# High parts of the expert weights on ScalarE, their exchanges respaced, in a two-layer attention and expert kernel

## The chip, the core and the metric

One core of a Trainium2 chip runs the whole program. TensorE multiplies, VectorE, ScalarE and GpSimd work on 128 partitions at a time, SyncE issues transfers. Each engine takes its instructions in program order and waits at semaphores. The metric is the device time of one execution in microseconds; three executions of the kernel before took 1488.30, 1491.64 and 1493.28 us.

## What is computed

Eight batches of 256 tokens, 512 wide, pass through attention against a context, a ternary feed-forward layer, a second attention over channels, and a top-4 of 32 experts layer:

```python
x = x + xattn(layernorm(x), ctx, masks, Wq, bq, Wk, bk, Wv, bv, Wo, bo)   # 32 heads of 16, 8 key groups
x = x + ffn(layernorm(x), ternary(w1), ternary(w3), ternary(w2))          # hidden 1365
q = layernorm(x)
x = x + softmax(q.T @ ctx / sqrt(512), axis=ctx channels) applied to ctx  # 512 x 512 per batch
h = layernorm(x)                                                          # experts, 192 hidden
for gw, uw, dw, e in experts:                                             # E = 32, TOP_K = 4
    acc += w_tok[:, None] * ((silu(h @ gw.T) * (h @ uw.T)) @ dw.T)
x = x + acc
```

## The kernel before

Nearly all products are of float32 values split in two float16 parts, a high part (the value rounded) and a low part (what the rounding left). The program has three parts with barriers between them: preparation of the weights, the dense layers (`dense_layers`), and the experts' layer (`expert_layer`).

The dense part is a software pipeline over the batches, written out by hand for each engine: `step(b)` for b from -1 to 7. One pass works on batch b's feed-forward layer, channel attention and routing (the code calls this part `back`), on batch b + 1's attention scores and output (`c_too`), on batch b + 2's queries and keys (`d_too`, `e_too` for the loads and first layernorm of b + 3). The order of a pass on TensorE is: the up products w1 and w3 in six pairs of hidden tiles (the sixth has one tile), with the attention's first scores between them (L881, L775); the down products, high parts of g first, then low parts (L897); the turn of the row maxima (L782), the turn, keys and queries of b + 2; the channel scores (L845) among scores 0 to 15 (L794, L797); four groups of value products (L831, `pv`), the channel products (L855, L862); the turn of `xn` for the router (L734) between scores 11 and 12; the logits (L725 with `rw`); then the attention's output and the turn for the next up products. Scores u wait for exponential u - 2, since they share two pairs of banks.

What the other engines do for it: ScalarE writes tanh (L629), exponentials (L569, 16 a pass), and high parts (casts: L635 of g, L605 of turned operands, L610 of the rows, L619 of p). VectorE takes maxima of the scores (L1063), forms the gate product g (L1152, L1158), layernorm statistics and the like. GpSimd writes low parts (subtractions: L503 of g, L488 of rows, L523 of p, L436 and L515 of the context), takes the inverse square roots of all layernorms (L442: `rstd`, and `rstdf` for the first layernorm of b + 3), adds the bias `bo` to the residual (L447), and scatters a batch's rows to the experts' lists, eight indirect transfers (L481). VectorE's g for pair hp goes into a buffer of two, so from pair 2 on L1158 waits for the low part of pair hp - 2. VectorE's order in the middle is: channel softmax, `front_norm` of b + 3 (it needs `rstdf`), `context_high`, then the last layernorm LN4 of b (it needs `rstd`), on whose `xn` TensorE's turn L734 waits.

Beside all that, each pass splits eight chunks of expert weights (0 to 7; two buffers `w_raw` and `w_out`, even and odd). ScalarE's queue issues an exchange (`exchange_chunk(b, k)`): it waits until chunk k - 2 is split, stores it (L581) and loads chunk k in its place (L588, and L591 or two of L594). GpSimd splits a chunk (`split_chunk`) once it is loaded: a tiny addition (L463), three casts into the high part (L465), three subtractions into the low part (L469). Chunks 0, 1 and 2 are split behind the low parts of g of pairs 1, 3 and 4, chunks 3 and 4 ahead of the low parts of p, 5 and 6 behind the rows of LN4, 7 behind the next attention's last layernorm.

## Time and profile before

| | us |
|---|---|
| median of three executions | 1491.64 |
| lowest, highest | 1488.30, 1493.28 |
| profiled execution, whole time | 1496.14 |
| its span, first to last instruction | 1494.40 |
| TensorE busy (77% of the span) | 1151.8 |
| VectorE busy (57%) | 855.4 |
| GpSimd busy (51%) | 757.2 |
| ScalarE busy (31%) | 461.3 |
| TensorE's mean granted clock | 0.917 |

The busy times are sums over the whole program. The rows below are of single stretches of it: times are microseconds from the start of the span, a row of a timeline gives the start, the duration of the run of equal instructions, the engine, the line, and in brackets how long the engine had been idle and what ended that. A row by stretches gives the stretch, its length, the busy time of TensorE (and in parentheses its instructions), of its weight loads, VectorE, ScalarE and GpSimd, the mean granted clock, the mean busy share of the DMA engines and what they moved in GB/s. The granted clock is a share of TensorE's full clock, 2.4 GHz.

### The profile page before, as it was taken

What the parts mean: (1) busy time and instruction counts of PE and PEld (TensorE: products, weight loads), DVE (VectorE), ACT (ScalarE), POOL (GpSimd) and SP (SyncE); (2) the same over time, 40 slices, a digit from 0 to 9 for tenths busy, and PEclk for the clock granted to TensorE, in tenths of its full rate; (3) what the DMA queues carried; (4) which work ended last, traced back from release to release, by engine and by line L of the source; (5) the groups of instructions that cost most, each with busy time, mean ns of one, the idle gap of its engine ahead of it and who ended that gap; (6) DMA issues with size and microseconds to landing.
All of it is one profiled execution on the core that took longest, in us unless ns stands there. A gap on an engine that the chain in (4) does not pass through costs nothing. (4 is left out here: it accounts for less than half of the span.)

```text
span 1494.4 us, 25326 instructions
## 1 busy us (share of the span) xinstructions
PE 1151.8 (77%) x7838; PEld 669.9 (45%) x7839; DVE 855.4 (57%) x3185; ACT 461.3 (31%) x813; POOL 757.2 (51%) x939
## 2 busy tenths in 40 slices
PE   0248899888889889879889879850598899999980
PEld 0114464553563653653653633510354555555540
DVE  8754385764775865766765754443444454455542
ACT  5102316216216216216126115210132333333330
POOL 1510066576577576576575574766133444444440
PEclk9957999999999999999999889985799999999995
DMA  9161543943943944944844734545999999777769
GB/s 336 54 120 35 115 164 124 279 155 104 289 146 113 288 139 117 282 154 106 263 141 109 246 123 162 179 140 186 388 358 354 247 285 215 129 136 134 136 95 341
DMA packets 137203, 279.85 MB, mean 187 GB/s; under 512 B 15118, under 2 KB 50646, under 8 KB 136603
## 3 DMA queue, kind: packets, MB, share of 16 engines
q1 hardware_dynamic: 73738, 120.97, 27.4%
q10 hardware_dynamic: 44304, 115.09, 22.8%
q0 software_dynamic: 19072, 42.68, 14.5%
q8 instruction: 47, 0.77, 0.2%
q14 instruction: 42, 0.34, 0.1%
HBM read 174.75 MB, written 117.32 MB: 195 GB/s over the span
## 5 line engine op out<-in xcount | busy, mean ns | idle before, releaser
L1711 PE MATMUL bank<-ring,xT 128*128 x1140 | 217.6, 328 | 17.5 <-issue 15.6
L1063 DVE CUSTOM_DVE_ANT_0 probs<-bank,mask_q 128x256 f16<-128x256 f32 x512 | 189.7, 419 | 57.1 <-issue 55.3
L469 POOL TENSOR_TENSOR w_out<-w_raw,w_out 128x512 f16<-128x512 f32 (+1 forms) x192 | 187.7, 1005 | 5.2
L1632 POOL DMA_INDIRECT acc_dram<-y,index x95 | 148.2, 1560 | 30.2 <-issue 21.3
L775 PE MATMUL bank<-k_stack,q_stack 65*128 65x256 f16 x512 | 112.6, 306 | 60.5 <-DVE row_max L1063 38.2
L1711 PEld LDWEIGHTS bank<-ring,xT 128*128 128x128 f16 x1140 | 107.3, 97 | 100.7 <-issue 58.3
L569 ACT ACTIVATE probs<-bank 128x1024 f32<-128x1024 f32 x128 | 127.8, 1024 | 79.1 <-PE bank L797 78.8
L1631 POOL TENSOR_TENSOR last_nothing<-ones 1x1 f16<-1x1 f16 x95 | 18.8, 198 | 213.3 <-ACT y L1663 119.4
L442 POOL TENSOR_TENSOR rstd<-var_eps,neg_half 128x1 f32<-128x1 f32 x48 | 26.6, 554 | 185.3 <-DVE var_eps L1095 185.3
L1742 PE MATMUL bank<-ring,hT 128*128 x475 | 118.0, 379 | 0.5 <-DVE hT L1875 0.5
L794 PE MATMUL bank<-mask_k,ident 128*128 128x512 f16 x256 | 99.9, 390 | 16.0 <-DMA q_stack<-m_dram 10.8
L897 PE MATMUL bank<-w2t,shared 128*128 128x512 f16 x352 | 103.3, 422 | 8.0 <-POOL shared L503 5.8
L881 PE MATMUL bank<-xT,w1t 128*128 128x256 f16 x704 | 103.3, 296 | 3.6 <-ACT xT L605 3.5
L797 PE MATMUL bank<-q_stack,k_stack 68*128 68x512 f16 x256 | 99.6, 389 | 0.0
L775 PEld LDWEIGHTS bank<-k_stack,q_stack 65*128 65x128 f16 x512 | 46.8, 105 | 114.1 <-DVE row_max L1063 73.9
L465 POOL CAST w_out<-w_raw 128x512 f16<-128x512 f32 (+1 forms) x192 | 96.0, 531 | 0.0
L1875 DVE COPY hT<-bank 128x384 f16<-128x384 f16 x95 | 33.9, 357 | 104.2 <-PE bank L1732 102.9
L881 PE MATMUL bank<-xT,w3t 128*128 128x256 f16 x704 | 93.4, 278 | 0.0
L1663 ACT ACTIVATE y<-bank,gain 128x512 f32<-128x512 f32 x95 | 65.3, 687 | 71.7 <-PE bank L1742 41.0
L629 ACT ACTIVATE shared<-bank,half_s 128x512 f32<-128x512 f32 (+1 forms) x48 | 31.3, 652 | 175.3 <-PE bank L881 148.7
L1864 DVE TENSOR_TENSOR h<-silu,bank 128x192 f32<-128x192 f32 x95 | 33.6, 354 | 88.4 <-ACT silu L1653 88.4
L881 PEld LDWEIGHTS bank<-xT,w1t 128*128 128x128 f16 x704 | 70.9, 104 | 22.9 <-issue 5.2
(239 smaller groups left out, 2176.4 us busy)
## 6 DMA issues: line engine op xcount, KB each, us to landing
w_dram<-w_out ACTq DMA_DIRECT2D x66, 640.0 KB, 3.6
ring<-w_dram SPq DMA_DIRECT2D x32, 1280.0 KB, 11.0
x_rows<-xs_dram ACTq DMA_DIRECT2D x95, 264.0 KB, 3.7
w_raw<-gu ACTq DMA_DIRECT2D x64, 384.0 KB, 5.0
xs_dram<-zeros_dram SPq DMA_DIRECT2D x8, 1056.0 KB, 16.0
q_stack<-q_dram SPq DMA_DIRECT2D x32, 256.0 KB, 8.1
w_raw<-da ACTq DMA_DIRECT2D x32, 256.0 KB, 5.3
w_raw<-db ACTq DMA_DIRECT2D x64, 128.0 KB
```

What stands on the lines that cost most here:

```text
L465: ins = pool.tensor_copy(dst, src)
L469: ins = pool.tensor_tensor(dst, src, high, ALU.subtract)
L569: act.activation(probs[:, u % PROBS], bank[:, 2 * (u % 2):2 * (u % 2) + 2, :].rearrange("p a n -> p (a n)"), ACT.Exp, scale=1.0 / 4.0).the ...
L775: last = pe.matmul(bank[:, 6 + u % 2, r * SEQ:(r + 1) * SEQ], q_stack[0:ROWS_A, h, qt * P:(qt + 1) * P], k_stack[0:ROWS_A, g, :], start=Tr ...
L794: pe.matmul(out.rearrange("p (a n) -> p a n", a=2), ident16[:], mask_k[:, kt, :].unsqueeze(1).to_broadcast([P, 2, SEQ]), start=True, stop= ...
L797: last = pe.matmul(out, k_stack[0:ROWS_B, g, kt * P:(kt + 1) * P], q_stack[0:ROWS_B, h:h + 2, :].rearrange("k h q -> k (h q)"), start=Fals ...
L881: last = pe.matmul(bank[:, 2 * (hp % 2) + which, a * SEQ:(a + 1) * SEQ], w[:, ft, h0:h0 + P], xT16[:, part, ft, :], start=(ft == 0 and par ...
L897: last = pe.matmul(bank[:, 4 + tt, :], g16[:, part, ht, tt * P:(tt + 1) * P], w2t[:, ht, :], start=(ht == 0 and part == HI), stop=(ht == H ...
L1063: last = dve.tensor_tensor_reduce(out=biased_scores[:, 2 * (u % 2) + r], in0=bank[:, 6 + u % 2, r * SEQ:(r + 1) * SEQ], in1=mask_q[:, qt, ...
L1632: pool.indirect_dma_start(out=acc_dram[u % 2], out_offset=bass.IndirectOffsetOnAxis(ap=index[:, u], axis=0), in_=y32[:, u % XBUFS, :], in_ ...
L1711: last = pe.matmul(bank[:, 2 + u % 2, 0:GU], xT[:, u % XBUFS, lp, ft, :], columns(slot, ft // 2, rp, ft % 2 * GU, GU), start=(ft == 0 and ...
L1742: last = pe.matmul(bank[:, 6 + u % 2, :], hT[:, u % 2, left_, :], columns(slot, half, part, 2 * GU, DM), start=(j == 0), stop=(j == len(pr ...
```

## The change

Of each chunk, the high part is now written by ScalarE (`chunk_high`, three `act.copy`, which waits for the load and the store), and GpSimd only subtracts (`chunk_low`, which waits for the high part). The tiny addition L463 goes. Places in a pass:

| chunk | exchange before, now | high part now (ScalarE) | low part now (GpSimd) |
|---|---|---|---|
| 0 | behind, now ahead of, the operand of the next up products | after g's high part of pair 1 | behind g's low part of pair 1 |
| 1 | after g's high part of pair 0, the same | pair 3 | pair 3 |
| 2 | pair 3, the same | pair 5 | pair 5 (was 4) |
| 3 | pair 5, the same | ahead of exponential 0 | after the bias |
| 4 | ahead of the rows' high parts, now ahead of exponential 0 | after exponential 7 | behind the low parts of p (was ahead) |
| 5 | after the high parts of p, the same | after exponential 11 | behind the rows of LN4, the same |
| 6 | after exponential 9, the same | after the last raw copy | the same |
| 7 | behind the output's operand, now between exponentials 14 and 15 | behind the output's operand | the same |

The bias is added by GpSimd behind the rows of LN3 instead of between g's low parts of pairs 2 and 3.

```diff
-    SPLIT_AT = {1: 0, 3: 1, 4: 2}
+    LOW_AT = {1: 0, 3: 1, 5: 2}
     EXCHANGE_AT = {0: 1, 3: 2, 5: 3}
+    HIGH_AT = {1: 0, 3: 1, 5: 2}
...
+        def chunk_low(b, k):
+            pool.wait_ge(s["chunk_hi"], CHUNKS_STEP * b + k + 1)
+            for dst, src, high in zip(halves_out(k % 2, LO), halves_in(k % 2), halves_out(k % 2, HI)):
+                ins = pool.tensor_tensor(dst, src, high, ALU.subtract)
+            ins.then_inc(s["chunk_lo"], 1)
...
                 rows_low(b, LN3)
-                split_chunk(b, 3)
-                split_chunk(b, 4)
+                if c_too:
+                    add_bias(b + 1)
+                chunk_low(b, 3)
                 for et in range(FT):
                     pool.wait_ge(s["p_hi"], b * FT + et + 1)
...
+                chunk_low(b, 4)
...
+        def chunk_high(b, k):
+            u = k % 2
+            act.wait_ge(chunk_loaded[u], (4 * b + k // 2 + 1) * (32 if u == 0 else 48))
+            act.wait_ge(chunk_stored[u], (4 * b + k // 2 + 1) * 16)
+            for dst, src in zip(halves_out(u, HI), halves_in(u)):
+                ins = act.copy(dst, src)
+            ins.then_inc(s["chunk_hi"], 1)
...
             if c_too:
-                exponentials(c, (6, 7, 8, 9))
+                exponentials(c, (6, 7))
+            if back:
+                chunk_high(b, 4)
+            if c_too:
+                exponentials(c, (8, 9))
                 keep_raw(c, 0)
             if back:
                 exchange_chunk(b, 6)
             if c_too:
                 exponentials(c, (10, 11))
             if back:
+                chunk_high(b, 5)
                 rows_high(LN4, 0)
...
             if c_too:
-                exponentials(c, (14, 15))
+                exponentials(c, (14,))
+            if back:
+                exchange_chunk(b, 7)
+            if c_too:
+                exponentials(c, (15,))
                 keep_raw(c, 1)
+            if back:
+                chunk_high(b, 6)
+            if c_too:
                 high_part(c, T_ATTN_OUT, 6)
             if back:
-                exchange_chunk(b, 7)
-            if c_too:
+                chunk_high(b, 7)
+            if c_too:
+                exchange_chunk(c, 0)
                 high_part(c, T_FFN, 2)
-                exchange_chunk(c, 0)
```

GpSimd in the up stage of batch 1, before, from g's low part of pair 2 to that of pair 4 (L503; L447 is the bias, L515 the context's low part, `w_out<-w_raw` are the casts of chunk 1):

```order
L503 TENSOR_TENSOR shared<-shared 128x512
L447 TENSOR_TENSOR xres<-xres,bo_row 128x1024
L515 TENSOR_TENSOR ctx<-ctx_raw,ctx 128x1024
L503 TENSOR_TENSOR shared<-shared 128x512
L463 TENSOR_TENSOR pool_nothing<-ones 1x1
L465 CAST w_out<-w_raw 128x4x128
L465 CAST w_out<-w_raw 128x4x64
L465 CAST w_out<-w_raw 128x512
L469 TENSOR_TENSOR w_out<-w_raw,w_out 128x4x128
L469 TENSOR_TENSOR w_out<-w_raw,w_out 128x4x64
L469 TENSOR_TENSOR w_out<-w_raw,w_out 128x512
L503 TENSOR_TENSOR shared<-shared 128x512
```

The same place now, to g's low part of the last pair (L502; L468 subtracts chunk 1, L512 is the context's):

```order
L502 TENSOR_TENSOR shared<-shared 128x512
L512 TENSOR_TENSOR ctx<-ctx_raw,ctx 128x1024
L502 TENSOR_TENSOR shared<-shared 128x512
L468 TENSOR_TENSOR w_out<-w_raw,w_out 128x4x128
L468 TENSOR_TENSOR w_out<-w_raw,w_out 128x4x64
L468 TENSOR_TENSOR w_out<-w_raw,w_out 128x512
L502 TENSOR_TENSOR shared<-shared 128x512
L502 TENSOR_TENSOR shared<-shared 128x256
```

The bias and the casts are gone from between g's low parts, and chunk 2 no longer stands between the last two.

GpSimd in the middle stage before, from chunk 4's subtractions on (L523 the four low parts of p, L442 the inverse square roots, L436 the context of b + 3, L488 the rows):

```order
L469 TENSOR_TENSOR w_out<-w_raw,w_out 128x4x128
L469 TENSOR_TENSOR w_out<-w_raw,w_out 128x4x64
L469 TENSOR_TENSOR w_out<-w_raw,w_out 128x512
L523 TENSOR_TENSOR shared<-shared 128x512 x4
L442 TENSOR_TENSOR rstdf<-var_epsf,neg_half 128x1 x2
L436 TENSOR_TENSOR ctxT<-ctxT_raw,ctxT 128x1024
L442 TENSOR_TENSOR rstd<-var_eps,neg_half 128x1 x2
L488 TENSOR_TENSOR xs_row<-xn,xs_row 128x512 x2
```

The same place now, from chunk 3's subtractions on:

```order
L468 TENSOR_TENSOR w_out<-w_raw,w_out 128x4x128
L468 TENSOR_TENSOR w_out<-w_raw,w_out 128x4x64
L468 TENSOR_TENSOR w_out<-w_raw,w_out 128x512
L521 TENSOR_TENSOR shared<-shared 128x512 x4
L468 TENSOR_TENSOR w_out<-w_raw,w_out 128x4x128
L468 TENSOR_TENSOR w_out<-w_raw,w_out 128x4x64
L468 TENSOR_TENSOR w_out<-w_raw,w_out 128x512
L456 TENSOR_TENSOR rstdf<-var_epsf,neg_half 128x1 x2
L450 TENSOR_TENSOR ctxT<-ctxT_raw,ctxT 128x1024
L456 TENSOR_TENSOR rstd<-var_eps,neg_half 128x1 x2
L487 TENSOR_TENSOR xs_row<-xn,xs_row 128x512 x2
```

Chunk 4's three subtractions stand between the low parts of p and the square roots of b + 3's first layernorm.

ScalarE in the middle stage now, from chunk 5's exchange (L580, L596, L602) on (L568 are exponentials 6 to 9, L589 the casts of chunk 4, L574 the raw copy); before, four exponentials stood in one row there:

```order
L580 DMA w_dram<-w_out 128x2560
L596 DMA w_raw<-gu 128x768
L602 DMA w_raw<-db 64x512 x2
L568 ACTIVATE probs<-bank 128x1024 x2
L589 CAST w_out<-w_raw 128x4x128
L589 CAST w_out<-w_raw 128x4x64
L589 CAST w_out<-w_raw 128x512
L568 ACTIVATE probs<-bank 128x1024 x2
L574 COPY shared<-bank 128x1024
```

The high part that GpSimd's subtraction of chunk 4 needs stands behind exponential 7.

## Rows read from the trace of the kernel before

**Rows 1.** Costliest groups: busy us, mean ns, idle before

```profile
L469 POOL TENSOR_TENSOR w_out<-w_raw,w_out 128x512 f16<-128x512 f32 (+1 forms) x192 | 187.7, 1005 | 5.2
...
L465 POOL CAST w_out<-w_raw 128x512 f16<-128x512 f32 (+1 forms) x192 | 96.0, 531 | 0.0
```

**Rows 2.** Us, busy PE, PEld, DVE, ACT, POOL, clock, DMA; batches 0-6

```profile
177.95:218.47 40.52, 38.72 (x285) 27.30 (x286) 34.04 (x177) 7.25 (x13) 24.60 (x29) 0.96 0.55 195
279.74:326.69 46.95, 40.61 (x284) 27.95 (x285) 34.86 (x184) 7.19 (x13) 37.02 (x45) 0.93 0.66 247
391.33:437.89 46.56, 41.96 (x285) 28.72 (x286) 34.87 (x184) 7.19 (x13) 36.76 (x45) 0.88 0.65 242
499.31:546.74 47.43, 41.26 (x285) 28.28 (x286) 34.87 (x184) 7.19 (x13) 36.60 (x45) 0.90 0.64 238
609.50:657.07 47.57, 41.34 (x285) 28.41 (x285) 34.78 (x184) 7.18 (x13) 36.80 (x45) 0.91 0.65 240
719.95:768.93 48.98, 41.52 (x284) 28.43 (x285) 34.86 (x184) 7.30 (x13) 37.10 (x45) 0.90 0.62 222
830.23:879.16 48.93, 43.34 (x285) 29.60 (x285) 34.83 (x184) 7.30 (x13) 37.13 (x45) 0.87 0.66 236
```

**Rows 3.** Line 503 (low part of g): who waited for it, us, times

```profile
  DVE shared L1158: 33.3, 19
```

**Rows 4.** TensorE in time, down products of batch 7: start, us

```profile
967.38 4.49 PE L897 MATMUL bank<-w2t,shared 128*128 128x512 f16 x20 [1.60 <-ACT shared L635]
...
977.28 5.30 PE L897 MATMUL bank<-w2t,shared 128*128 128x512 f16 x12 [4.58 <-POOL shared L503]
```

**Rows 5.** GpSimd in time, batch 3, middle stage

```profile
571.73 1.15 POOL L523 TENSOR_TENSOR shared<-shared 128x512 f16<-128x512 f32 x1 [0.74 <-ACT shared L619]
572.84 0.55 POOL L442 TENSOR_TENSOR rstdf<-var_epsf,neg_half 128x1 f32<-128x1 f32 x1
```

**Rows 6.** VectorE in time, same place

```profile
573.43 0.55 DVE L1011 TENSOR_SCALAR xin<-xin,momentsf,rstdf 128x512 f32<-128x512 f32 x1 [3.32 <-POOL rstdf L442]
```

**Rows 7.** ScalarE in time, batch 3

```profile
575.38 1.02 ACT L569 ACTIVATE probs<-bank 128x1024 f32<-128x1024 f32 x1 [1.58 <-PE bank L797]
577.98 1.94 ACT L569 ACTIVATE probs<-bank 128x1024 f32<-128x1024 f32 x2 [1.58 <-PE bank L797]
...
583.20 1.94 ACT L569 ACTIVATE probs<-bank 128x1024 f32<-128x1024 f32 x2 [1.51 <-PE bank L797]
585.02 1.14 ACT L610 CAST xs_row<-xn 128x512 f16<-128x512 f32 x2
...
590.68 1.94 ACT L569 ACTIVATE probs<-bank 128x1024 f32<-128x1024 f32 x2
```

**Rows 8.** TensorE in time, batch 3, and one turn of batch 7

```profile
582.45 1.09 PE L734 MATMUL bank<-ident,xn 128*128 128x128 f32 x8
...
588.94 0.76 PE L725 MATMUL bank<-rw,xT 128*128 128x32 f16 x24 [0.79 <-DVE xT L1122]
...
592.67 1.92 PE L831 MATMUL bank<-probs,v_ones 128*32 128x512 f32 x16 [1.22 <-ACT probs L569]
...
1009.93 1.97 PE L734 MATMUL bank<-ident,xn 128*128 128x128 f32 x8 [5.39 <-DVE xn L1100]
```

**Rows 9.** Batch 5: exponential 7, deviation of last layernorm

```profile
796.97 1.02 ACT L569 ACTIVATE probs<-bank 128x1024 f32<-128x1024 f32 x1 [1.58 <-PE bank L797]
...
799.68 0.56 POOL L442 TENSOR_TENSOR rstd<-var_eps,neg_half 128x1 f32<-128x1 f32 x1 [5.21 <-DVE var_eps L1095]
```

**Rows 10.** Chunk 7's exchange in batch 3, and GpSimd's wait for it

```profile
598.62 0.33 ACTq L581 DMA_DIRECT2D w_dram<-w_out  x1
...
599.47 1.13 ACTq L594 DMA_DIRECT2D w_raw<-db  x2
...
614.87 0.19 POOL L463 TENSOR_TENSOR pool_nothing<-ones 1x1 f16<-1x1 f16 x1 [7.47 <-DMA w_raw<-db]
```

**Rows 11.** By stretches, the end of batch 3's pass: last DMA share, GB/s

```profile
595.50:605.50 10.00, 8.01 (x47) 4.15 (x45) 7.58 (x22) 1.25 (x3) 2.22 (x3) 1.00 1.25 105
```

More of the change, by code:

```diff
@@ L303, in wait_apart, with halves_in, halves_out @@
         dve.memset(nothing[:, 0:1], 0.0)
+    def halves_in(u):
+        gu_raw = w_raw[:, u, 0:2 * GU].rearrange("p (t n) -> p t n", t=2)
+        return (gu_raw[:, :, 0:2 * P].rearrange("p t (m n) -> p t m n", m=2),
+                gu_raw[:, :, 2 * P:].rearrange("p t (m n) -> p t m n", m=2), w_raw[:, u, 2 * GU:])
+    def halves_out(u, part):
+        gu_out = w_out[:, u, part, 0:2 * GU].rearrange("p (t m n) -> p t m n", t=2, m=2)
+        return gu_out[:, :, :, 0:P], gu_out[:, :, :, P:INTER], w_out[:, u, part, 2 * GU:]
     def all_steps(step):
@@ L508, in step @@
                         scatter_rows(b - 1, 1)
-                    if hp in SPLIT_AT:
-                        split_chunk(b, SPLIT_AT[hp])
+                    if hp in LOW_AT:
+                        chunk_low(b, LOW_AT[hp])
                     if hp == 2:
-                        if c_too:
-                            add_bias(b + 1)
                         pool.wait_ge(s["ctx_hi"], b + 1)
@@ L532, in step @@
                 rows_low(b, LN4)
-                split_chunk(b, 5)
-                split_chunk(b, 6)
+                chunk_low(b, 5)
+                chunk_low(b, 6)
             if c_too:
@@ L537, in step @@
             if back:
-                split_chunk(b, 7)
+                chunk_low(b, 7)
         pool.wait_ge(s["started"], 1)
@@ L638, in step @@
                             exchange_chunk(b, EXCHANGE_AT[j])
+                        if j in HIGH_AT:
+                            chunk_high(b, HIGH_AT[j])
             if d_too:
@@ L642, in step @@
             if back:
-                exchange_chunk(b, 4)
                 if b > 0:
@@ L653, in step @@
                 queries_high(d, (2, 3))
+            if back:
+                exchange_chunk(b, 4)
+                chunk_high(b, 3)
             if c_too:
@@ L706, in step @@
             if c_too:
+                exponentials(c, (15,))
+                keep_raw(c, 1)
+            if back:
+                chunk_high(b, 6)
+            if c_too:
+                high_part(c, T_ATTN_OUT, 6)
+            if back:
+                chunk_high(b, 7)
+            if c_too:
+                exchange_chunk(c, 0)
                 high_part(c, T_FFN, 2)
-                exchange_chunk(c, 0)
         front_high(0)
```

20 lines of the change are left out of this document (removed).

## The prediction

> **What bounds the kernel now.** The expert part runs after a barrier and is not touched, so I read the dense part only: nine passes, of which a middle one takes some 110 us (batch 4 to batch 5: 719.95 less 609.50 [rows 2]). I looked first at the busy time by stretches, one stretch for each batch from TensorE's first w1 product to its transpose of the row maxima [rows 2]. Batch 0 needs 40.52 us for it, batches 1 to 6 need 46.56 to 48.98. TensorE has the same work in all seven; what differs is GpSimd, busy 24.60 us in batch 0, which has no scatter, and 36.60 to 37.13 in the others. Then who waits for GpSimd there: VectorE's gate product waits for the low part of g two pairs earlier, 33.3 us in 19 waits [rows 3]. TensorE in turn waits for VectorE's row maxima. So in this stage GpSimd's queue is too long and sets the pace. From the row maxima to the end of the pass it is different: TensorE waits little, and what it waits for is a chain through VectorE, GpSimd and ScalarE, one small step after another [rows 5 to 9].
>
> **The gain: GpSimd in the up stage.** A chunk costs it 1.50 us of casts and 2.93 us of subtractions (96.0 and 187.7 us over 64 chunks) [rows 1]. Between the first w1 product and the last low part of g it loses the casts of three chunks (4.5), the subtraction of chunk 2, which now follows the last g (2.9), and the bias: 7.4 us and an addition over 1024 columns, most of what the eight scatters put on top of batch 0 (37.02 less 24.60 us busy). So I expect of batches 1 to 6 what batch 0 shows. The sum of [rows 2] over them is 286.4 us, six times 40.52 is 243.1: 43 us. Bounds: nothing would be gained if VectorE or TensorE were the limit by themselves, and batch 0 speaks against that; 45 if batch 0's own small waits go too. ScalarE gets the casts, but is busy 7.2 to 7.3 us of 47 there. One place is tight, the exchange and the cast ahead of the tanh of the last pair; I take 2 us off for it: 41. Batch 7 has no scores to compute and waits 1.60 us for ScalarE and 4.58 us for GpSimd; its last 12 down products then take 5.30 us where 20 took 4.49 just before (2.7 us too many) [rows 4]. I count 8 of these 8.9. **Gain 49 us**, between 36 and 54.
>
> **Loss one: the square roots behind chunk 4.** In the middle stage GpSimd used to subtract chunk 4 ahead of the four low parts of p. Now it does so behind them and ahead of the deviations of the front (rstdf) and of the last layernorm (rstd), and before it can, it waits for chunk 4's high part, which ScalarE writes only after the exponentials 6 and 7. In batch 3: exponential 7 begins at 575.38 and ends at about 576.3; three casts follow (two of 512 columns take 1.14 us, the one of 256 is put at 0.3: 1.45) [rows 7] to 577.8; the subtraction of 2.93 ends at 580.7. The deviation now begins at 572.84, right behind the last low part of p [rows 5]. It would be 7.9 us late. VectorE already waits for it 3.32 us [rows 6], in program order ahead of everything it does for the last layernorm, and TensorE turns xn at 582.45 directly behind scores 10 and 11 [rows 8]; it would turn it at 590.4. Of this 0.9 us comes back, since exponentials 10 and 11 are done by then and 12 needn't queue: 7.0 us. But TensorE has then stood still for 8 us, and its clock will be at the lower level: the same turn at 0.5 took 1.97 us instead of 1.09 [rows 8], and the scores and value products behind it likewise, until the clock rises. The turn alone loses 0.9; two 512-column scores and eight value products follow it at once and would lose about as much, so I take 1.7 more: 8.7. The front's deviation stands there in batches 0 to 4 only: 5 x 8.7 = **43.5 us**, from 5 x 7.0 = 35 to 5 x 10.5 = 52.
>
> In batches 5 and 6 only the last layernorm's deviation stands behind it. Batch 5: exponential 7 at 796.97, so the subtraction ends at 802.4 against 799.68 [rows 9], 2.7 late; what then counts is ScalarE, where the casts of chunk 5 stand between exponential 11 and the high parts of the rows, which now follow it without a gap (583.20 + 1.94, then 585.02) [rows 7], and all up to the logits' operand comes behind them. That is 1.5 us each, **3 us**. In batches 0 to 4 these casts are hidden in the longer wait. The casts of chunk 4 themselves fit the 1.58 us that ScalarE idles before exponential 8 [rows 7], those of chunk 3 the wait for the first scores, those of chunk 6 under TensorE's transposes of the attention: nothing.
>
> **Loss two: an exchange ahead of the last exponential.** Chunk 7's exchange is issued between exponentials 14 and 15. Before, it stood behind the copies for the output product, in a gap. Its four issues take from 598.62 to 600.60 [rows 10], 2.0 us, and start while exponential 14 runs (1.94 for two) [rows 7]. So exponential 15 ends 1.2 us later, and TensorE's last value products already wait 1.22 us for it [rows 8]: 7 batches x 1.2 = **8.4 us** (7 to 10.5).
>
> **Loss three: the load of chunk 7.** Its casts now stand on ScalarE ahead of the operand of the next up product. Exchanged from 598.62 on, the chunk was there at 614.87 [rows 10], 16 us later, since the 16 DMA engines are full with small packets (1.25 at 105 GB/s) [rows 11]. Brought forward by 7 us it has some 15 us until ScalarE needs it, and the first two find the engines half idle. I take 0.5 us a batch, **3.5 us**, from nothing to 2.5 each (17). The tail of batch 7 comes out even: its exchange of chunk 7 goes out earlier, its last layernorm later.
>
> **The sum.** -49 + 43.5 + 3 + 8.4 + 3.5 = +9.4 us. The profiled execution took 1496.14 us, 1.74 more than its span; it lies 4.5 above the median of 1491.64. Against its own time the changed kernel would take 1505.5, as a median 1501.
>
> A rule of the skill bears on loss three. The 595.5 to 605.5 stretch moves 105 GB/s with every engine busy [rows 11], and the queue of ScalarE gets little of it. The Trainium skill, "DMA: Bandwidth & Descriptors", Queues, rings and completion order, says that each DMA engine goes round the queues it has work for, a packet at a time. By that rule chunk 7, moved into the loads of q_stack, takes its share at once, lands early and delays q_stack instead. By the row its landing stays late. By the rule loss three would be the wait for q_stack, by the row that of the casts; no row here separates them, and both stay in the bounds.
>
> **The rivals.** (1) *The late square root is made up behind TensorE's turn*, at the chain from there to the logits, 6.5 us in batch 3 (582.45 to 588.94) [rows 8]: ScalarE has exponentials 10 and 11 and chunk 5's casts behind it by then and needs to wait for nothing. From 6.8 us lost a batch downwards the kernel is not slower: 49 - 14.9 for the other losses is 34, over 5 batches. For it speaks that most of those 6.5 us are ScalarE's queue; against it, that TensorE's own turn, scores and value products still take nearly 5 of them, at full clock. If half of the 7.9 comes back it costs 4.0 a batch: 20 instead of 43.5, 1478 us, faster. (2) *Chunk 7's load stops ScalarE* ahead of the up product, 4 us more in each of 7 batches: 1501 + 28 = 1529. For it: the 16 us of [rows 10]; against: the earlier start. (3) *Half the gain fails* because VectorE, busy 34.8 of 47 us [rows 2], can't follow: +22, 1523. (4) *The edits change nothing that counts*, waits merely swap places: 1492.
>
> **How the numbers follow.** A measurement of this kernel tells about 0.3% (4.5 us) from no change. Forecast 0.62 (of it faster 0.02, same 0.13, slower 0.47), rival 1 0.14, rival 2 0.12, rival 3 0.08, rival 4 0.04. Faster 0.16, same 0.17, slower 0.67. The forecast's own range by its bounds is 1484 to 1522; taking in rivals 2 and 3 gives 1482 to 1530 and leaves out rival 1.
>
> **What would show it.** Right: stretches of 40 to 42 us in [rows 2] with no wait for the low part of g; in batches 0 to 4 an idle time of about 8 us before TensorE turns xn, a GpSimd wait of 5 us for ScalarE ahead of chunk 4's subtraction, and VectorE waiting some 11 us for rstdf; from the logits' products to the next w1 product 1 to 3 us more than the 20.6 of batch 3 (588.94 to 609.50) [rows 2, 8]. In batches 5 and 6 a wait of 2 us there instead of 8. Wrong: a turn of xn without that wait, stretches of 44 us or more in batches 1 to 6, or ScalarE idle for a DMA ahead of chunk 7's casts.

## The result, and the profile after

The changed kernel takes 1527.34 us in the median of four runs (1523.89 to 1529.55), beside 1492.46 of the kernel before (four runs, 1488.30 to 1494.24). The ratio is 1.0235, with a 95% interval of 1.0215 to 1.0255: slower by 34.9 us. The forecast was 1501.

The profiled execution of the changed kernel took 1523.89 us, with a span of 1522.1, so the two traces differ by 27.7 us and the medians by 34.9. The 7.2 between them are no work that the traces show: the profiled run of before lay above its median (1496.14 and 1492.46) and that of after below its own (1523.89 and 1527.34). All that follows is accounted against the 27.7.

I cut both traces at the same three points of TensorE in every pass: the first w1 product, the transpose of the row maxima, and the first product for the logits. Each stretch is the difference of two starts (us):

| stretch, batches | before | after | change, all passes |
|---|---|---|---|
| up stage, w1 product to maxima, 1 to 6 (mean) | 47.7 | 40.1 | -45.6; -0.6 in batch 0 |
| middle stage, maxima to logits, 0 to 4 (mean) | 42.2 | 51.5 | +46.5 |
| the same, 5 and 6 (mean) | 40.7 | 44.0 | +6.7 |
| logits to the next w1 product, 0 to 6 (mean) | 20.6 | 24.8 | +29.4 |
| batch 7, w1 product to logits | 72.2 | 64.0 | -8.2 |

With 0.7 us less ahead of the first w1 product, and nothing behind the last logits, this is +27.5 of the 27.7.

**The up stage.** The same seven stretches as in [rows 2] (us; busy of PE, PEld, DVE, ACT, POOL with counts; clock, DMA share, GB/s):

```profile
177.25:217.20 39.95, 38.22 (x285) 27.23 (x285) 34.30 (x177) 11.47 (x22) 17.19 (x16) 0.97 0.50 165
292.51:332.37 39.86, 38.60 (x285) 27.41 (x285) 35.13 (x184) 11.47 (x22) 25.96 (x26) 0.96 0.65 229
407.42:447.83 40.41, 39.15 (x285) 27.78 (x285) 34.77 (x184) 11.48 (x22) 25.64 (x26) 0.95 0.66 234
523.31:564.15 40.84, 39.23 (x284) 27.80 (x285) 35.12 (x184) 11.53 (x22) 25.64 (x26) 0.94 0.64 229
639.56:679.94 40.38, 39.13 (x285) 27.77 (x285) 35.11 (x184) 11.47 (x22) 25.62 (x26) 0.95 0.66 229
760.14:800.00 39.86, 38.60 (x285) 27.41 (x285) 35.12 (x184) 11.47 (x22) 25.89 (x26) 0.96 0.62 217
866.70:906.18 39.48, 38.23 (x284) 27.24 (x285) 35.11 (x184) 11.47 (x22) 25.84 (x26) 0.97 0.62 218
```

All are now as long as batch 0's. In batches 1 to 6 GpSimd is busy 25.6 to 26.0 us, where it was 36.6 to 37.1, and ScalarE 11.5 where it was 7.2. Who waited for the low part of g answers to [rows 3]: 33.3 us in 19 waits have become

```profile
  DVE shared L1182: 0.2, 1
```

The groups of the chunks on the page answer to [rows 1]. The casts are ScalarE's, and GpSimd now waits for them:

```profile
L468 POOL TENSOR_TENSOR w_out<-w_raw,w_out 128x512 f16<-128x512 f32 (+1 forms) x192 | 190.8, 1021 | 165.6 <-ACT w_out L589 165.6
...
L589 ACT CAST w_out<-w_raw 128x512 f16<-128x512 f32 (+1 forms) x192 | 92.4, 548 | 51.8 <-issue 48.6
```

**The middle stage, batch 3.** GpSimd, then VectorE, ScalarE and TensorE in time (start, length, engine, line, operation, what it waited for):

```profile
588.62 1.15 POOL L521 TENSOR_TENSOR shared<-shared 128x512 f16<-128x512 f32 x1 [0.75 <-ACT shared L627]
594.70 2.91 POOL L468 TENSOR_TENSOR w_out<-w_raw,w_out 128x512 f16<-128x512 f32 x3 [4.93 <-ACT w_out L589]
597.57 0.55 POOL L456 TENSOR_TENSOR rstdf<-var_epsf,neg_half 128x1 f32<-128x1 f32 x1
...
605.98 0.55 POOL L456 TENSOR_TENSOR rstd<-var_eps,neg_half 128x1 f32<-128x1 f32 x1 [1.74 <-DVE var_eps L1119]
606.50 1.15 POOL L487 TENSOR_TENSOR xs_row<-xn,xs_row 128x512 f16<-128x512 f32 x1
```

```profile
598.15 0.55 DVE L1035 TENSOR_SCALAR xin<-xin,momentsf,rstdf 128x512 f32<-128x512 f32 x1 [11.15 <-POOL rstdf L456]
...
606.57 1.36 DVE L1124 TENSOR_SCALAR xn<-res,moments,rstd 128x512 f32<-128x512 f32 x1 [0.67 <-POOL rstd L456]
```

```profile
592.27 1.02 ACT L568 ACTIVATE probs<-bank 128x1024 f32<-128x1024 f32 x1 [1.58 <-PE bank L821]
593.19 1.43 ACT L589 CAST w_out<-w_raw 128x512 f16<-128x512 f32 x3
594.87 1.94 ACT L568 ACTIVATE probs<-bank 128x1024 f32<-128x1024 f32 x2 [0.24 <-PE bank L821]
```

```profile
607.99 1.97 PE L758 MATMUL bank<-ident,xn 128*128 128x128 f32 x8 [8.64 <-DVE xn L1124]
...
615.08 0.76 PE L749 MATMUL bank<-rw,xT 128*128 128x32 f16 x24
...
620.52 3.32 PE L855 MATMUL bank<-probs,v_ones 128*32 128x512 f32 x16 [2.94 <-ACT probs L568]
```

Chunk 4's subtraction waits 4.93 us for ScalarE's casts behind exponential 7, and the deviation of the front begins behind it, at 597.57, 7.80 us after the last low part of p has ended (588.62 + 1.15). VectorE waits 11.15 us for it, where [rows 6] had 3.32, and TensorE stands 8.64 us ahead of the turn of xn, which then takes 1.97 us instead of 1.09 [rows 8]. From the maxima on, the turn comes 8.1 us later than before (43.8 us behind them for 35.7), and 0.8 of it is VectorE's second normalisation in the rows above, 1.36 us where 0.55 is usual; from the turn to the logits it is 0.6 more (7.1 us for 6.5).

**Behind the logits.** The same batch, from the logits at 615.08 to the next w1 product at 639.56. ScalarE's exponentials 14 and 15 with chunk 7's exchange between them, then the second normalisation of LN2 on VectorE and GpSimd's subtraction of chunk 7:

```profile
616.81 1.02 ACT L568 ACTIVATE probs<-bank 128x1024 f32<-128x1024 f32 x1
616.83 0.33 ACTq L580 DMA_DIRECT2D w_dram<-w_out  x1
617.20 0.46 ACTq L596 DMA_DIRECT2D w_raw<-gu  x1
617.68 1.66 ACTq L602 DMA_DIRECT2D w_raw<-db  x2
619.44 1.02 ACT L568 ACTIVATE probs<-bank 128x1024 f32<-128x1024 f32 x1 [1.61 <-issue]
```

```profile
636.68 1.37 DVE L1124 TENSOR_SCALAR xn<-res,moments,rstd 128x512 f32<-128x512 f32 x1 [0.67 <-POOL rstd L456]
```

```profile
636.09 0.55 POOL L456 TENSOR_TENSOR rstd<-var_eps,neg_half 128x1 f32<-128x1 f32 x1 [2.40 <-DVE var_eps L1119]
636.61 3.08 POOL L468 TENSOR_TENSOR w_out<-w_raw,w_out 128x512 f16<-128x512 f32 x3
```

These 24.5 us were 20.6. Three things make the difference in batch 3. The last value products start 5.44 us behind the logits (615.08 to 620.52), where it was 3.73 [rows 8]: 1.71 us, nearly the 1.61 ("issue") that ScalarE stood still for its own four DMA issues. They then take 3.32 us instead of 1.92: 1.40. And a normalisation takes 1.37 us that takes 0.55 elsewhere: 0.82. Together 3.93 of 3.92. Over the seven passes the first comes to 12.4 us. The second comes to 10.5, and the products behind add 1.8 in the three passes whose clock stayed at the lower level: the value products ran at a granted clock of 0.50 to 0.64 in all seven, behind idle times of 2.9 to 3.3 us, and at 1.00 in all seven of the kernel before, behind 1.22. The third comes to 4.4 and not to seven times 0.82, since in batch 6 the kernel before had a long one of its own, 1.85 us. Together they are 29.1 of the 29.4.

**Batches 4 and 6** lose 12.4 and 5.5 us in the middle stage, batches 0 to 3 8.5 in the mean and batch 5 1.2. Their first scores wait for the stacked maxima, first before and then now, batch 4 and then batch 6:

```profile
670.57 0.39 PE L794 MATMUL bank<-mask_k,ident 128*128 128x512 f16 x1 [2.73 <-DMA q_stack<-m_dram]
```

```profile
694.72 0.39 PE L818 MATMUL bank<-mask_k,ident 128*128 128x512 f16 x1 [4.02 <-DMA q_stack<-m_dram]
```

```profile
889.96 0.61 PE L794 MATMUL bank<-mask_k,ident 128*128 128x512 f16 x1 [0.25 <-DMA q_stack<-m_dram]
```

```profile
919.88 0.39 PE L818 MATMUL bank<-mask_k,ident 128*128 128x512 f16 x1 [3.15 <-DMA q_stack<-m_dram]
```

The wait itself is not new, it grew by 1.3 and 2.9 us. In batches 1, 2, 3 and 5 it is 0.79 to 1.24 us in the change and was 1.15 to 2.56, so that batch 4's first score comes 14.8 us behind the maxima and batch 3's 12.0.

### The profile page after: what moved, and what is told of

Read it like the earlier page. It is cut to its first block and busy times, and to the rows that moved or that the text cites. A ratio compares the mean times of both kernels' runs of the same rounds, so it can differ in the third digit from the quotient of the medians.

```text
span 1522.1 us, 25262 instructions
## 1 busy us (share of the span) xinstructions
PE 1155.6 (76%) x7838; PEld 674.1 (44%) x7839; DVE 844.2 (55%) x3185; ACT 550.7 (36%) x1005; POOL 656.6 (43%) x683
## 3 DMA queue, kind: packets, MB, share of 16 engines
q0 software_dynamic: 19072, 42.68, 14.1%
## 5 line engine op out<-in xcount | busy, mean ns | idle before, releaser
L468 POOL TENSOR_TENSOR w_out<-w_raw,w_out 128x512 f16<-128x512 f32 (+1 forms) x192 | 190.8, 1021 | 165.6 <-ACT w_out L589 165.6
L1087 DVE CUSTOM_DVE_ANT_0 probs<-bank,mask_q 128x256 f16<-128x256 f32 x512 | 189.2, 419 | 40.5 <-issue 38.2
L568 ACT ACTIVATE probs<-bank 128x1024 f32<-128x1024 f32 x128 | 128.6, 1024 | 86.1 <-PE bank L821 74.1
L799 PE MATMUL bank<-k_stack,q_stack 65*128 65x256 f16 x512 | 108.1, 296 | 33.2 <-DMA q_stack<-q_dram 19.3
L589 ACT CAST w_out<-w_raw 128x512 f16<-128x512 f32 (+1 forms) x192 | 92.4, 548 | 51.8 <-issue 48.6
L1655 POOL TENSOR_TENSOR last_nothing<-ones 1x1 f16<-1x1 f16 x95 | 18.3, 192 | 213.6 <-ACT y L1687 117.2
L758 PE MATMUL bank<-ident,xn 128*128 128x128 f32 x192 | 37.0, 337 | 84.4 <-DVE xn L1124 80.8
L855 PE MATMUL bank<-probs,v_ones 128*32 128x512 f32 x512 | 75.4, 715 | 22.1 <-ACT probs L568 22.1
L921 PE MATMUL bank<-w2t,shared 128*128 128x512 f16 x352 | 89.1, 379 | 0.5 <-ACT shared L643 0.4
L1677 ACT ACTIVATE silu<-bank 128x192 f32<-128x192 f32 x95 | 31.4, 330 | 139.4 <-PE bank L1735 124.9
## 6 DMA issues: line engine op xcount, KB each, us to landing
xs_dram<-zeros_dram SPq DMA_DIRECT2D x8, 1056.0 KB, 16.5
```

The source lines that it names most:

```text
L468: ins = pool.tensor_tensor(dst, src, high, ALU.subtract)
L568: act.activation(probs[:, u % PROBS], bank[:, 2 * (u % 2):2 * (u % 2) + 2, :].rearrange("p a n -> p (a n)"), ACT.Exp, scale=1.0 / 4.0).the ...
L589: ins = act.copy(dst, src)
L799: last = pe.matmul(bank[:, 6 + u % 2, r * SEQ:(r + 1) * SEQ], q_stack[0:ROWS_A, h, qt * P:(qt + 1) * P], k_stack[0:ROWS_A, g, :], start=Tr ...
L921: last = pe.matmul(bank[:, 4 + tt, :], g16[:, part, ht, tt * P:(tt + 1) * P], w2t[:, ht, :], start=(ht == 0 and part == HI), stop=(ht == H ...
L1087: last = dve.tensor_tensor_reduce(out=biased_scores[:, 2 * (u % 2) + r], in0=bank[:, 6 + u % 2, r * SEQ:(r + 1) * SEQ], in1=mask_q[:, qt, ...
```

## Experiments

All times are medians, each with the kernel before measured on the same chip; "less" and "more" are against the change's 1527.3 unless another kernel is named, and the intervals of the ratios reach 3 to 7 us to either side. "Middle" is the stretch from the maxima to the logits, "late" that from the logits to the next w1 product, "up" the mean of batches 1 to 6.

| kernel | us | ratio to before, 95% | up | middle, 0 to 3 | middle, 4 | late |
|---|---|---|---|---|---|---|
| before | 1492.5 | | 47.7 | 42.1 | 42.6 | 20.6 |
| the change | 1527.3 | 1.0215 to 1.0255 | 40.1 | 50.6 | 55.0 | 24.8 |
| e1_low4 | 1505.4 | 1.0027 to 1.0095 | 39.9 | 41.3 | 48.4 | 28.5 |
| e2_exch7 | 1507.8 | 1.0062 to 1.0158 | 40.4 | 50.5 | 57.6 | 21.5 |
| e3_high7 | 1525.0 | 1.0173 to 1.0266 | 40.6 | 50.9 | 52.3 | 23.7 |
| e10_exch4 | 1519.1 | 1.0137 to 1.0209 | 40.0 | 50.8 | 51.5 | 24.9 |
| e7_both | 1478.9 | 0.9868 to 0.9940 | 40.3 | 41.3 | 47.1 | 24.0 |
| e12_three | 1471.2 | 0.9841 to 0.9895 | 40.4 | 41.6 | 42.5 | 24.0 |
| e8_bias | 1476.5 | 0.9843 to 0.9913 | 45.0 | 41.5 | 45.7 | 20.7 |
| e6_upcasts | 1457.2 | 0.9709 to 0.9804 | 42.0 | 43.0 | 44.6 | 20.6 |
| e9_pair4 | 1463.5 | 0.9753 to 0.9827 | 41.2 | 43.6 | 44.6 | 20.6 |
| e11_best | 1447.6 | 0.9682 to 0.9727 | 41.3 | 41.9 | 42.3 | 20.6 |

### The square root behind chunk 4

```diff
 # GpSimd
                                        ALU.subtract).then_inc(s["p_lo"], 1)
-                chunk_low(b, 4)
...
                 rows_low(b, LN4)
+                chunk_low(b, 4)
                 chunk_low(b, 5)
 # ScalarE
                 keep_raw(c, 0)
-            if back:
-                exchange_chunk(b, 6)
...
                 high_part(b, T_ROUTER, 4)
+                exchange_chunk(b, 6)
```

> The changed kernel with chunk 4's low halves moved on GpSimd from behind p's low parts to behind LN4's rows, so that the deviations of the front and of LN4 no longer stand behind them, and chunk 6's exchange moved on ScalarE behind the router's high part, since it waits for those low halves. Theory A (the late square root of the front costs what the middle stage lost): from the row maxima's turn to the logits the five stretches of batches 0 to 4, 50 to 55 us in the changed kernel, fall back to 41 to 44, so 5 x 8.7 = 43 us less, 1484 us. Rival B (the square root's delay only hides a transfer, the stacked queries or chunk loads, or the lower granted clock that the stage has anyway): under 15 us less, 1512 or more. Theory C, beside A: what is left over the kernel before lies behind the logits, 29 us over seven batches, and stays.

1505.4 us, 22 less (26 by the ratios). The middle stage of batches 0 to 3 fell from 50.6 to 41.3: theory A's 8.7 a batch is shown in full (9.3). The 0.8 us by which it is below the kernel before can be the exchange of chunk 6, which the same edit takes from ahead of exponential 10. Batch 4 kept 48.4, with a wait of 6.0 us for the maxima. But the late stretch grew from 24.8 to 28.5 us and gave back 3.7 in each of seven batches. The trace says why: my place for chunk 6's exchange was a bad one.

```profile
586.94 1.08 ACT L613 CAST xT<-bank 128x512 f16<-128x512 f32 x2
590.84 0.33 ACTq L580 DMA_DIRECT2D w_dram<-w_out  x1
591.21 0.45 ACTq L596 DMA_DIRECT2D w_raw<-gu  x1
591.68 0.97 ACTq L599 DMA_DIRECT2D w_raw<-da  x1
592.75 1.02 ACT L568 ACTIVATE probs<-bank 128x1024 f32<-128x1024 f32 x1 [4.74 <-issue]
```

The exchange waits for chunk 4's low halves until 590.84, and exponential 13 behind it for 4.74 us. An exchange that stands ahead of an exponential holds it, by its own issues and by what it waits for. That is the same mistake as the one in the change, made once more.

### The exchange ahead of exponential 15

```diff
-                exponentials(c, (14,))
+                exponentials(c, (14, 15))
             if back:
                 exchange_chunk(b, 7)
             if c_too:
-                exponentials(c, (15,))
                 keep_raw(c, 1)
```

> The changed kernel with one pair of steps swapped on ScalarE: the exponential of unit 15 goes ahead of chunk 7's exchange, whose DMA issues then fall into ScalarE's wait for the last product with the probabilities. Theory A (the exchange holds the exponential for its issue, 1.61 us in the trace, and TensorE, idle for 2.9 us, then runs that product at the lower clock, 3.32 instead of 1.92 us): 1.7 + 1.4 = 3.1 us per batch, seven batches, 22 us less, 1505. Rival B (the product's clock is set by the longer idle time ahead of the router's turn): 1.7 us per batch alone, 12 less, 1515. Rival C (chunk 7's load, now issued 5 us later, makes ScalarE wait ahead of the FFN's high part): no gain or a loss, 1527 or more.

1507.8 us, 19.5 less, and the late stretch fell by 3.3 us to 21.5: theory A. The last value products are back at the length and the wait of the kernel before, in batch 3 as in the other six:

```profile
607.39 1.92 PE L854 MATMUL bank<-probs,v_ones 128*32 128x512 f32 x16 [1.22 <-ACT probs L568]
```

Chunk 7's load cost nothing although it was issued later (rival C). The granted clock of these products is 1.00 in all seven passes again, although the idle time of 8.6 us ahead of the turn is still there, so rival B falls: in these passes the lower clock came with the exchange ahead of exponential 15 and went with it. A short wait can meet the lower clock for another reason, though. e7_both, below, waits 1.17 us ahead of these products in its batches 2 and 3, and they take 1.92 us in one and 3.58 in the other:

```profile
476.15 1.92 PE L855 MATMUL bank<-probs,v_ones 128*32 128x512 f32 x16 [1.17 <-ACT probs L568]
...
579.25 0.77 PE L749 MATMUL bank<-rw,xT 128*128 128x32 f16 x24 [1.51 <-DVE xT L1146]
...
582.18 0.63 PE L821 MATMUL bank<-q_stack,k_stack 68*128 68x512 f16 x1
583.99 3.58 PE L855 MATMUL bank<-probs,v_ones 128*32 128x512 f32 x16 [1.17 <-ACT probs L568]
```

In its batch 3 the clock had fallen before that wait: the granted clock is 0.5 from 580.5 on, the scores ahead of the wait take 0.63 us each instead of 0.38, and what stands ahead of them is an idle time of 1.51 us before the logits, where the kernel before had 0.79 [rows 8]. So the 1.17 us just ahead of the products did not set their level there.

### GpSimd beside VectorE's normalisation

```diff
             if c_too:
                 high_part(c, T_ATTN_OUT, 6)
-            if back:
-                chunk_high(b, 7)
             if c_too:
                 exchange_chunk(c, 0)
                 high_part(c, T_FFN, 2)
+            if back:
+                chunk_high(b, 7)
```

> The changed kernel with chunk 7's high halves moved on ScalarE behind the FFN's high part, so that GpSimd's low halves of chunk 7 no longer lie beside VectorE's second normalisation of LN2. Theory A (VectorE is slowed by GpSimd's halves: that normalisation takes 1.37 us in the changed kernel and 0.55 in the kernel before): 0.8 us per batch, 7 batches, 5.6 us less, 1521.5. Rival B (the scatter behind the low halves of chunk 7, now about 3 us later, holds the low parts of g in the up stage): 1 to 3 us per batch, 7 to 20 us more, 1534 to 1547.

1525.0 us: 2.4 less, within what the two can be told apart by. The stage says more: the late stretch fell from 24.8 to 23.7, a little more than theory A's 0.8, and the normalisation is short again:

```profile
638.20 0.55 DVE L1124 TENSOR_SCALAR xn<-res,moments,rstd 128x512 f32<-128x512 f32 x1 [0.67 <-POOL rstd L456]
```

The up stage gave 0.5 us a batch of it back, which fits rival B in kind, at a fraction of its price.

### Chunk 4's exchange among the maxima's transfers

```diff
             if back:
+                exchange_chunk(b, 4)
                 if b > 0:
...
             if back:
-                exchange_chunk(b, 4)
                 chunk_high(b, 3)
```

> The changed kernel with chunk 4's exchange back ahead of LN3's rows, where the kernel before has it, 8 us earlier. Theory A (in batches 4 and 6 the scores wait 4.02 and 3.15 us for the stacked maxima, since chunk 4's transfers are now issued together with theirs): the stretch from the row maxima's turn to the router's falls by 4 us in batch 4 and 3 in batch 6, the others stay: 7 us less, 1520. Theory D, beside it (chunk 4 lands earlier but its high halves stand where they stood, so nothing else moves). Rival B (the wait for the stacked maxima has another cause, such as the next batch's inputs): under 2 us.

1519.1 us, 8.3 less: theory A. Middle stages fell from 55.0 to 51.5 in batch 4 and from 45.9 to 40.9 in batch 6, and the others moved by 0.5 us at most. In the change, the DMA queues of SyncE and ScalarE begin to issue all of this within 1.1 us in batch 4, SyncE's the two loads of the stacked maxima, 24 KB each, and ScalarE's a store of 640 KB and loads of the same size:

```profile
688.82 0.64 SPq L390 DMA_DIRECT2D q_stack<-m_dram  x2
```

```profile
689.02 0.33 ACTq L580 DMA_DIRECT2D w_dram<-w_out  x1
...
689.39 0.44 ACTq L596 DMA_DIRECT2D w_raw<-gu  x1
689.87 0.97 ACTq L599 DMA_DIRECT2D w_raw<-da  x1
```

The exchange begins 0.2 us behind the first of the maxima's loads here and in batch 6 0.5 us ahead of it, but 1.2 us behind it in batches 0 to 3 and 5: that is what sets these two batches apart. In e10_exch4 the exchange begins at 682.03 and the load of the stacked maxima at 690.24, 8.2 us behind it. A wait of 2.19 us is left there, less than the 2.73 of the kernel before, and in batch 6 none:

```profile
693.79 0.39 PE L818 MATMUL bank<-mask_k,ident 128*128 128x512 f16 x1 [2.19 <-DMA q_stack<-m_dram]
```

### All losses undone

e7_both is e1_low4 with both exchanges, of chunks 6 and 7, behind exponential 15; e12_three adds e10_exch4's edit.

```diff
                 high_part(b, T_ROUTER, 4)
-                exchange_chunk(b, 6)
...
-                exponentials(c, (14,))
+                exponentials(c, (14, 15))
+            if back:
+                exchange_chunk(b, 6)
+            if c_too:
+                keep_raw(c, 1)
             if back:
                 exchange_chunk(b, 7)
             if c_too:
-                exponentials(c, (15,))
-                keep_raw(c, 1)
+                high_part(c, T_ATTN_OUT, 6)
             if back:
                 chunk_high(b, 6)
             if c_too:
-                high_part(c, T_ATTN_OUT, 6)
+                high_part(c, T_FFN, 2)
             if back:
                 chunk_high(b, 7)
             if c_too:
                 exchange_chunk(c, 0)
-                high_part(c, T_FFN, 2)
```

> The changed kernel with chunk 4's low halves behind LN4's rows as before in e1_low4, and no exchange between two exponentials: chunk 6's and chunk 7's exchanges both go behind the exponential of unit 15, and the high halves of 6 and 7 behind the high parts of the attention's output and of the FFN's operand. Theory A (the two losses are separate and add up, and what e1_low4 gave back behind the logits was its misplaced exchange, 4.74 us of ScalarE): middle stage as in e1_low4 (35 us), stretch behind the logits 21.5 us as in e2_exch7 or 20.3 as in the kernel before; 1527 - 41 - 22, 1464 us. Rival B (six chunks in the second half of a batch need their place on ScalarE wherever they stand, so that a later step pays): the stretch behind the logits stays at 24 us or more, 1480 to 1490.

> e7_both with chunk 4's exchange back ahead of LN3's rows as in e10_exch4: the changed kernel's division of the work (all high halves on ScalarE) with all three losses undone. Theory A (the losses add up): 8 us less than 1479, 1471, still above e11_best's 1444 by what the second half's high halves and exchanges cost ScalarE behind the logits. Rival B (with the square root on time the earlier load of chunk 4 collides with the stacked queries): no gain, 1479.

1478.9 and 1471.2 us. The middle stage adds up as theory A has it, and e12_three came where it was expected. The late stretch did not: 24.0 us in both, not 21.5 or 20.3, which is rival B's number. The stretch is some 24 us over seven passes longer than before in e12_three, and 14.1 of them are not ScalarE's place but a transfer. TensorE's first product of the next up stage waits for the next queries in 5 of the 7 passes, the longest time 5.2 us:

```profile
PE bank L905 <- DMA q_stack<-q_dram: 14.1, 5, 5.2
```

```profile
600.77 1.44 PE L905 MATMUL bank<-xT,w1t 128*128 128x256 f16 x6 [5.18 <-DMA q_stack<-q_dram]
```

In four passes the last value products also start 0.7 to 1.6 us later behind the logits, and in two of these they run at the lower clock (1.5 and 1.7 us more). The rest isn't divided up.

Two exchanges 3 us apart put some 2.5 MB on ScalarE's queue (twice a store of 640 KB and loads of as much) while SyncE's brings the stacked queries. Here the Trainium skill, "DMA: Bandwidth & Descriptors", Queues, rings and completion order, says that each DMA engine serves the queues in turn, a packet at a time. By that an exchange moved into the queries' loads makes these late, and the trace of e12_three agrees: their transfers took 12.4 us in the median where they took 8.1 in the kernel before. The exchange is not spared either, as ScalarE waits 0.6 to 2.1 us for a load of chunk 6 in 5 of the 7 passes. In the changed kernel the queries took 9.6 us in the median, and no w1 product waited for them.

### What of the change is worth something

```diff
 # e8_bias: the kernel before, and
                     if hp == 2:
-                        if c_too:
-                            add_bias(b + 1)
...
                 rows_low(b, LN3)
+                if c_too:
+                    add_bias(b + 1)
```

> The kernel before with one step of the change alone: the bias is added behind LN3's rows instead of behind pair 2. Theory A (in batches 1 to 6 the up stage ends with GpSimd's work, so each us taken off it there is a us of the stage; in the middle stage the step's 2.35 us fit into 0.3 + 0.3 + 1.6 + 0.7 us that GpSimd waits there ahead of the front's square root): 2.35 us in 7 batches, 16 less, 1476. Rival B (the waits in the middle stage are no slack, since the channels' low product is what ends the stage): 1 to 2 us per batch given back, 1486. Rival C (the up stage ends with the row maxima on VectorE and not with GpSimd): up stretches stay at 47 us, 1493.

1476.5 us, 16.5 less than the kernel before: theory A to the microsecond, by sums that partly offset each other. The up stage fell by 2.7 us a batch, and the middle stage of batches 0 to 3 did not grow (41.5 and 42.1). That of batch 4 did, by 3.1 us, in which the granted clock was 0.93 where it had been 1.00; what lowered it there isn't shown. GpSimd's waits there are slack for work of its own; what the change put behind them was a wait for another engine.

```diff
 # e6_upcasts: the kernel before, and
-    SPLIT_AT = {1: 0, 3: 1, 4: 2}
+    SPLIT_AT = {1: 0, 3: 1, 5: 2}
+    HIGH_AT = {1: 0, 3: 1, 5: 2}
...
                     if hp in SPLIT_AT:
-                        split_chunk(b, SPLIT_AT[hp])
+                        chunk_low(b, SPLIT_AT[hp])
                     if hp == 2:
-                        if c_too:
-                            add_bias(b + 1)
...
                         if j in EXCHANGE_AT:
                             exchange_chunk(b, EXCHANGE_AT[j])
+                        if j in HIGH_AT:
+                            chunk_high(b, HIGH_AT[j])
...
                 inverse_deviation(b, LN4)
+                if c_too:
+                    add_bias(b + 1)
                 rows_low(b, LN4)
```

> The kernel before with only the up stage of the change: the high halves of chunks 0, 1 and 2 written by ScalarE (chunk 2's behind pair 5), chunks 3 to 7 left whole on GpSimd where they were, all exchanges where they were, and the bias added behind LN4's deviations. Theory A (the gain in the up stage, 46 us over batches 1 to 6 and 8 in batch 7, needs only this, and the losses come from chunks 4 to 7): 1492.5 less 54, 1438; chunk 2's low halves and the later exchange of chunk 4 may give back 1 us per batch, 1445. Rival B (with chunk 2 in pair 5 everything behind is late by its 4 us, as GpSimd has 0.3 us to spare ahead of p's low parts): 3 to 4 us per batch given back, 1465. Rival C (the up stage's gain is only time moved, and TensorE's lower clock takes it back): about 1490.

1457.2 us, 36 less than the kernel before, not 54. The up stage is 42.0, somewhat longer than in the change, and the middle stage of batches 0 to 3 is 43.0 where e8_bias had 41.5. The first suspicion was the late chunk 2:

```diff
-    SPLIT_AT = {1: 0, 3: 1, 5: 2}
-    HIGH_AT = {1: 0, 3: 1, 5: 2}
+    SPLIT_AT = {1: 0, 3: 1, 4: 2}
+    HIGH_AT = {1: 0, 3: 1, 4: 2}
```

> e6_upcasts with chunk 2's two halves back behind pair 4. Theory A (e6_upcasts lost 1.8 us per batch between the row maxima's turn and the router's, since chunk 2 in pair 5 puts off its store and the loads behind it): the stretch goes back from 37.3 to 35.5 us and the up stage stays at 41 to 42: 12 us less than 1457, 1445. Rival B (the up stage needs pair 4 free of the 2.9 us): up stretches go back to 43 us, 1457 or more.

1463.5 us, no better, with a middle stage of 43.6: theory A fell. The trace of e6_upcasts names another cause, the place that I had picked for the bias. GpSimd, VectorE and TensorE in batch 3:

```profile
566.60 2.34 POOL L459 TENSOR_TENSOR xres<-xres,bo_row 128x1024 f32<-128x1024 f32 x1
```

```profile
566.66 2.56 DVE L1130 TENSOR_SCALAR xn<-res,moments,rstd 128x512 f32<-128x512 f32 x1 [0.67 <-POOL rstd L454]
```

```profile
569.28 0.98 PE L764 MATMUL bank<-ident,xn 128*128 128x128 f32 x7 [2.00 <-DVE xn L1130]
```

VectorE's normalisation, 0.55 us by itself, begins 0.06 us behind the bias step and ends 0.28 us behind it: it did nothing until that was done. Moving the bias alone tests it:

```diff
                 rows_low(b, LN3)
+                if c_too:
+                    add_bias(b + 1)
...
                 inverse_deviation(b, LN4)
-                if c_too:
-                    add_bias(b + 1)
```

> e6_upcasts with the bias behind LN3's rows, where the changed kernel and e8_bias have it, instead of behind LN4's deviations. In e6_upcasts VectorE's second normalisation of LN4 took 2.56 us instead of 0.55, beginning with GpSimd's bias step (566.66 and 566.60) and ending with it (569.2 and 568.9), and TensorE waited 2.00 us ahead of the router's turn. Theory A (a normalisation of VectorE that begins beside a long GpSimd operation lasts until that one ends): the turn's wait goes, the stretch from the row maxima's turn to the router's falls from 37.3 to 35.5, 1.9 us in 7 batches, 13 less than 1457, 1444. Rival B (the 2.35 us of bias, moved ahead of chunks 3 and 4, now push the front's square root, since GpSimd casts these chunks itself and chunk 2 is behind pair 5): 1.5 to 2 us per batch given back, 1457.

1447.6 us over five rounds, 0.9704 of the kernel before (0.9682 to 0.9727): 42.6 us faster (1490.21 beside it), 9.6 better than e6_upcasts by the medians and 8 by the ratios, and within 4 us of what theory A gave. The wait of 2.00 us is gone and the normalisation is back at 0.55. The middle stage of batches 0 to 3 fell by 1.1 us for the 1.9 expected, and the up stage by 0.7:

```profile
562.27 0.55 DVE L1130 TENSOR_SCALAR xn<-res,moments,rstd 128x512 f32<-128x512 f32 x1 [0.67 <-POOL rstd L454]
```

This version beats both kernels. It takes from the change only the up stage: three of eight chunks cast by ScalarE, chunk 2 behind the last pair, the bias in the middle stage.

## Why the prediction was wrong

Its direction was right, and the cause that it named first is the largest one. The size was not: the trace moved by 27.7 us where the sum said 9.4, and of the 34.9 between the medians 7.2 lie in where the two profiled runs fell.

- **What bounds the kernel, and the gain.** Right: 54.4 us where 49 were counted. The 2 us for a tight place at the last pair's tanh were not needed (40.1 in the mean, batch 0 had 40.5), and batch 7 gained 8.2 for 8.
- **Loss one, the square roots.** Right in place and sequence, and in total: 8.5 us a batch in batches 0 to 3 for 8.7, and e1_low4 brought 9.3 back. That it fits this well is in part luck. 0.8 of it is VectorE's normalisation of 1.36 us, which the sum didn't have, and the time after the turn grew by 0.6 us where 1.7 for the clock less 0.9 won back were put. The five middle stages lost 46.5 us for 43.5, some 4 of them in batch 4 alone, by the maxima. Rival 1 (made up behind the turn) didn't come true: the chain from the turn to the logits took 7.1 us in batch 3, not less than 6.5.
- **Loss two, the step that failed.** The prediction put it: "exponential 15 ends 1.2 us later", 7 x 1.2 = 8.4, and at most 10.5. It lets the four issues run beside exponential 14, and the delay is then what sticks out behind it. The place was right, and that overlap too (616.83 beside 616.81), but the issues took 2.5 us there (616.83 to 619.34) for the 2.0 of [rows 10], and ScalarE stood still for 1.61; TensorE's products came 12.4 us later over seven passes. And the term lacks the clock altogether: the products behind the wait cost 12.3 us more at the lower level. That is 24.7 us for 8.4; e2_exch7 gave 3.3 a batch back in this stretch, 23.3 in all. A wait on TensorE was priced at the wait alone here, though the same sum had counted the clock behind the long wait in loss one.
- **Loss three** was right that something of chunk 7's halves reaches the next up product, and wrong in what. ScalarE waited for the load in none of the seven passes, nor TensorE for the queries. Their price of 0.8 us in each of six passes came by VectorE's normalisation, which stood still for GpSimd's subtraction: 4.4 us over all where 3.5 were put. Rival 2, the load that stops ScalarE, would have given the right total, 1529, by a wait that isn't in the trace.
- **Left out altogether:** chunk 4's exchange meets the transfers of the row maxima. The prediction followed where its casts and its subtraction went, and not its three DMA issues, which the edit moved 7.9 us later in batch 4: 8.3 us by e10_exch4, in batches 4 and 6 alone.

Losses two and three came to 29.4 for 11.9, 17.5 of the 18.3 that the trace has over the sum. The middle stages' excess (46.5 for 43.5, 6.7 for 3, chunk 4's exchange above all) and the larger gain (54.4 for 49) nearly offset each other. The range was narrower than the terms' own bounds, too: added up, these give 1483 to 1538, and 1522 leaves out the 17 of loss three.

The signs that the prediction named came out so. Right: up stretches of 40 to 42 us (39.5 to 40.8 in all seven), no wait for the low part of g (0.2 us in one), GpSimd's wait of 5 us (4.93), VectorE's of 11 (11.15), TensorE's of 8 (8.64; 1.70 in batches 5 and 6 for 2). Missed: 1 to 3 us more behind the logits, which were 3.9 in batch 3.

What would have shown it ahead: the prediction's own row of exponential 15's wait [rows 8] says that nothing can be put ahead of it for free, and the 2.0 us of issues stood in [rows 10].

## What to carry to other kernels

Work that is moved to an idle engine has three prices: the wait of its old engine for it (here a subtraction queued ahead of a square root, 9 us a batch), what it puts ahead of that engine's own critical step, and its DMA issues, which belong behind the last critical step before a natural wait, and not two exchanges together there (e12_three). Move only what stands in the stage that the old engine bounds: the casts of 3 chunks and the bias brought 43 us, and with the other 5 chunks' casts and three exchanges moved too it was a loss of 35, or with the orders mended a gain of 19 (e12_three). Work of the engine itself can fit into its waits for next to nothing, as the bias did behind LN3's rows (behind LN4's deviations it cost TensorE a wait of 2.0 us a batch); work that waits for another engine doesn't.

## What the runs showed of the hardware

VectorE's normalisation (one fp32 operand in SBUF, written to SBUF, 0.55 us) didn't run beside a GpSimd operation that began first: it took 1.36 beside one of 1.15 us (606.57 and 606.50 in the changed kernel), 2.56 beside one of 2.34, and ended 0.28 us behind either. What stood behind the square root in GpSimd's queue set how long the normalisation took. By the Trainium skill, "SBUF — State Buffer", SBUF: two separate sides, the two engines share a pair of ports, and of a GpSimd operation and a VectorE operation in a two-port mode the one that starts first holds it for its whole instruction; the trace agrees, in both lengths. Since it is GpSimd's square root that releases the normalisation, what stood next in GpSimd's queue without a wait of its own began just ahead of it, and the second normalisation of LN2 took 1.37 us in all seven passes of the changed kernel.

ScalarE stands still for its DMA issues: 1.61 us beside an exchange of four issues, where nothing else held it. And TensorE's last value products ran at either clock (1.92 or 3.58 us) behind the same wait of 1.17 us: behind it the clock was what it had been ahead of it, 0.5 from 580.5 on in the slower case, while the waits of 2.9 us and more in the changed kernel had the lower level behind them in all seven passes.
